# Adding the causal mask of the maxima tiles on VectorE instead of TensorE in the second attention

## The chip, the cores and the metric

The kernel runs on the 8 cores of one Trainium2 chip. Each core computes the first layers for one of four sequences (two cores share a sequence) and the last one for its half of the tokens, with no exchange between the cores. The metric is the device time of the slowest core in microseconds. TensorE (PE) multiplies and writes PSUM, VectorE (DVE) and ScalarE (ACT) read PSUM and SBUF, GpSimd (POOL) works in SBUF, and SyncE (SP) issues the loads. Each engine runs its own list of instructions in order, and waits on semaphores for the others.

## The reference

Two layers follow one another, each of an attention-like part and a feed-forward part with modulated normalisation in front. The change lies in the attention of the second layer, with 16 heads, a sequence of 1024 tokens here and 64 channels a head:

```python
Q = jnp.einsum('bmd,hdk->bhmk', x, P_q)
Kt = jnp.einsum('bmd,hdk->bhmk', x, P_k)
Vt = jnp.einsum('bmd,hdv->bhmv', x, P_v)
logits = jnp.einsum('bhmk,bhnk->bhmn', Q, Kt) * scale
causal = jnp.tril(jnp.ones((m, m), dtype=bool))
logits = jnp.where(causal[None, None], logits, -jnp.inf)
weights = jax.nn.softmax(logits, axis=-1)
o = jnp.einsum('bhmn,bhnv->bhmv', weights, Vt)
y = jnp.einsum('bhmv,hdv->bmd', o, P_o)
```

## The kernel before

The first layer's feed-forward part is an attention too (in the code `moe` is true for it, and `S` is `mo`); the second layer's attention is `S = at`, `moe` false. One code serves both. The second attention has 8 rounds, one for each pair of heads (h = 0, 1).

A softmax needs the largest logit of each query first. So the kernel computes the logits twice. Once with the queries on the partitions, only to find their maxima: these are the **maxima tiles** `x{h}{i}{f}`, for query block i (128 queries, 0 to 7) and key half f (512 keys). Tile (i, f) has n = min(512, 128 i + 128 - 512 f) columns, so there are 12 tiles a head, 24 a round. Eight a head end on the diagonal: (0,0), (1,0), (2,0), (3,0), (4,1), (5,1), (6,1), (7,1), with 128, 256, 384 and 512 columns twice; the four plain ones, (4,0) to (7,0), have 512. TensorE makes a tile with one product (L1464) and, on the diagonal, adds the mask to its last 128 columns with a second product, of an identity with the constant `mask_qk` (L1467). VectorE takes the maximum of each row (L1808).

The second time the logits come with the keys on the partitions, and this is the main stream of a round: 16 slots u, j = u // 2 the key block, h = u % 2. In slot u TensorE makes the scores s{u} (L1485, L1486 and a mask product L1489) into banks 2 and 3 (h = 0) or 4 and 5 (h = 1), ScalarE takes the exponential e{u} (L1663), GpSimd adds it to the running sums (L1743), and in each odd slot from 3 on TensorE multiplies the weights of an earlier j with V (w0 to w7, L1518, into banks 0 and 1). w7 ends the round; ScalarE then copies the result O (L1672).

The maxima of a round are found one round ahead, between the slots of the round before. The steps are: `qk` (projections of Q and K, L643 to L645; ScalarE copies the high parts, L1625 and L1626, and VectorE the low parts, the "split", L1792 and L1795), `twice` and `dup` (copies by ScalarE), `V` (L1458, copied by ScalarE), the 24 tiles, M (L1773, VectorE joins the maxima of the two key halves, after the last tile of a head), and `last` (a transpose of the maxima by TensorE, L1426, and on VectorE R, L1776, which writes them into rows 64 to 71 of QB). The scores s0 and s1 of the next round wait for R0 and R1. In slot 1 TensorE also sums the denominators of the round before (L1530), and VectorE divides in slot 3 (the norm, L1827).

The order is written out by hand: `SLOTS[False]` has one string for each slot, in three parts: what stands before the scores, what stands behind them, and what stands behind w. All four engines follow the same table, each doing its share of a step. `OPENING[False]` lists the same steps for round 0, which stand by themselves ahead of round 0, without scores between them. `bank_turns` gives each product its PSUM bank in turn: banks 6 and 7 in the first eight slots, from slot 8 on banks 2 and 4 as well (later scores of a head need only its other bank); before it writes, TensorE waits until the last holder of the bank has been read (`bank_free`).

## Time and profile before

| | us |
|---|---|
| median of 3 runs (1368.22 to 1369.15) | 1368.68 |
| profiled execution | 1368.31 |
| its span on the slowest core (core 4; the cores lie between 1361.7 and 1366.8) | 1366.8 |
| second attention: opening from about 814, rounds from 840.45 to 1113.55 | about 300 |

A row of a timeline has a start, a length, the engine, the line of the code, the operation, what is written and read, the shape, the count, and in brackets the idle time in front with the engine and line that ended it. Rows of several instructions are merged. Instructions of one engine are pipelined: a row can begin before the one in front of it has ended, so what an instruction costs its engine is the distance from start to start.

### The profile page before, as it was taken

Reading aid. Unit: us, or ns where it says so; the run is one execution under the profiler, and the core shown is the slowest. Engines: PE = TensorE matmul, PEld = TensorE weight load, DVE = VectorE, ACT = ScalarE, POOL = GpSimd, SP = SyncE. Lnnn points to the kernel's source line nnn. Section 1 sums busy time; section 2 is a strip of 40 time slices with the busy share of each in tenths; the row PEclk is TensorE's granted clock in tenths of the full one; section 3 lists DMA queues with packets and bytes.
Section 4 is the critical chain, followed back from the end, with each engine's and each line's share of the span. In section 5 each row is a group of like instructions: output and inputs, shape, how many; then the busy total and the mean of one; then the engine's idle time right before and its main releaser. Section 6 shows DMA issues by size and latency. Waiting matters only on the chain.

```text
span 1366.8 us, 20986 instructions; the slowest of 8 cores (1361.7 to 1366.8 us)
## 1 busy us (share of the span) xinstructions
PE 1165.7 (85%) x6008; PEld 664.2 (49%) x6008; DVE 906.1 (66%) x1346; ACT 662.8 (48%) x889; POOL 597.8 (44%) x493
## 2 busy tenths in 40 slices
PE   5769999989998647989989977999999996798767
PEld 2546767666666434555543334555555542122123
DVE  3878888888785368878864446667677634677222
ACT  3446666665655332355330024666666633276623
POOL 7746565655553234866830002666666660000000
PEclk9779999999999768999999998999999998599969
DMA  5000000000000100000000000000000020000000
GB/s 170 14 1 3 3 3 3 3 3 4 3 3 2 39 1 1 21 27 25 1 1 16 28 15 6 7 7 7 7 7 1 1 76 0 1 1 1 1 0 8
DMA packets 8747, 17.80 MB, mean 13 GB/s; under 512 B 3200, under 2 KB 5120, under 8 KB 8096
## 3 DMA queue, kind: packets, MB, share of 16 engines
q1 hardware_dynamic: 8640, 16.47, 3.9%
q8 instruction: 55, 0.90, 0.3%
q14 instruction: 52, 0.43, 0.1%
HBM read 15.81 MB, written 0.66 MB: 12 GB/s over the span
## 4 chain that ended last, share of the span: by engine, by line
PE 56%; DVE 17%; ACT 14%; issue 11%; POOL 1%; DVEq 1%; ACTq 0%; POOLq 0%
PE PS L1518 6%; PE PS L1573 5%; PE PS L1464 4%; PE PS L1485 4%; PE PS L1486 3%; DVE arena L1808 2%; PE PS L2046 2%; PE PS L2068 2%; PE PS L643 2%; PE PS L2032 2%; PE PS L1530 2%; DVE arena L2181 2%; PE PS L722 2%; PE PS L645 2%; PE PS L644 2%
## 5 line engine op out<-in xcount | busy, mean ns | idle before, releaser
L1743 POOL TENSOR_TENSOR arena<-arena 128x896 f32<-128x896 f32 (+6 forms) x154 | 201.1, 1321 | 60.9 <-ACT arena L1663 60.2
L1663 ACT ACTIVATE arena<-PS 128x1024 f32<-128x1024 f32 (+3 forms) x192 | 124.5, 650 | 196.6 <-PE PS L1489 97.3
L1808 DVE TENSOR_REDUCE arena<-PS 128x1 f32<-128x512 f32 (+3 forms) x288 | 150.6, 552 | 71.9 <-PE PS L1467 40.7
L1485 PE MATMUL PS<-QA,KA 128*128 128x512 f32 (+3 forms) x288 | 118.7, 413 | 2.7 <-DVE QB L1776 2.5
L1518 PE MATMUL PS<-arena 128*64 128x512 f32 (+3 forms) x576 | 114.0, 502 | 0.5 <-issue 0.3
L1464 PE MATMUL PS<-KA,QA 128*128 128x512 f32 (+3 forms) x288 | 101.8, 403 | 9.9 <-ACT QA L1634 7.1
L1739 POOL TENSOR_TENSOR arena<-arena,one_col 128x1024 f32<-128x1024 f32 x22 | 41.3, 1893 | 151.2 <-ACT arena L1663 88.3
L2181 DVE TENSOR_REDUCE arena<-PS 128x1 f32<-128x512 f32 x128 | 82.5, 686 | 27.5 <-PE PS L2046 26.7
L1486 PE MATMUL PS<-QB,KB 72*128 72x512 f32 (+3 forms) x288 | 100.7, 351 | 0.0
L1464 PEld LDWEIGHTS PS<-KA,QA 128*128 128x128 f32 x288 | 54.4, 198 | 56.9 <-issue 52.8
L1074 DVE TENSOR_TENSOR arena<-PS,arena 128x512 f32<-128x512 f32 x64 | 44.1, 689 | 55.1 <-PE PS L722 42.4
L1995 POOL TENSOR_TENSOR arena<-arena 128x512 f32<-128x512 f32 x4 | 5.1, 1274 | 172.2 <-ACT arena L2117 172.2
L2136 ACT ACTIVATE arena<-PS 128x1024 f32<-128x1024 f32 x64 | 64.4, 1023 | 26.8 <-PE PS L2057 26.6
L722 PE MATMUL PS<-arena 128*128 128x256 f32 x256 | 70.8, 399 | 7.2 <-ACT arena L907 4.2
L1866 DVE TENSOR_TENSOR arena<-arena,PS 128x1024 f32<-128x1024 f32 x36 | 43.6, 1220 | 46.6 <-PE PS L1562 38.7
L897 ACT ACTIVATE arena<-PS 128x512 f32<-128x512 f32 x64 | 38.1, 595 | 71.6 <-PE PS L710 58.0
L1485 PEld LDWEIGHTS PS<-QA,KA 128*128 128x128 f32 x288 | 57.5, 200 | 25.1 <-issue 23.1
L1573 PE MATMUL PS<-arena 128*128 128x512 f32 x128 | 66.1, 642 | 4.2 <-DVE arena L1866 4.2
L2046 PE MATMUL PS<-arena,scan_w 64*128 64x512 bf16 x128 | 47.9, 433 | 17.4 <-DVE arena L2181 17.2
L1086 DVE SCALAR_TENSOR_TENSOR arena<-arena,PS 64x64 f32<-64x64 f32 x192 | 53.8, 280 | 11.9 <-DVE arena L1086 0.5
L555 POOL TENSOR_TENSOR arena<-arena 128x1024 f32<-128x1024 f32 x16 | 38.0, 2373 | 52.7 <-DVE arena L1053 52.7
L1486 PEld LDWEIGHTS PS<-QB,KB 72*128 72x128 f32 x288 | 55.8, 194 | 2.3
(347 smaller groups left out, 2828.2 us busy)
## 6 DMA issues: line engine op xcount, KB each, us to landing
scan_w<-in_proj SPq DMA_DIRECT2D x3, 1024.0 KB, 13.7
arena<-in_moe_v SPq DMA_DIRECT2D x4, 512.0 KB, 4.7
arena<-in_moe_out SPq DMA_DIRECT2D x4, 512.0 KB, 4.6
scan_w<-in_ffn_experts SPq DMA_DIRECT2D x1, 2048.0 KB, 11.2
scan_w<-in_scan_out SPq DMA_DIRECT2D x1, 1024.0 KB, 18.7
arena<-in_att_qk SPq DMA_DIRECT2D x8, 128.0 KB, 2.1
arena<-in_mod SPq DMA_DIRECT2D x1, 768.0 KB, 7.5
xT<-in_x SPq DMA_DIRECT2D x1, 512.0 KB, 4.3
```

What stands on the lines that cost most here:

```text
L722: last = mm(bank(5)[:, 2 * P * k:2 * P * k + 2 * P], Bro[par][:, P * c:P * c + P], Cblk[:, c].rearrange("n h t -> n (h t)"), start=True, s ...
L1464: last = mm(B[:, 0:k1 - k0], QA[:, par, h, P * i:P * i + P], KA[:, par, h, k0:k1], start=True, stop=not diag, skip_group_check=True)
L1485: mm(o, KA[:, par, h, P * j:P * j + P], QA[:, par, h, q0:q1], start=True, stop=False, skip_group_check=True)
L1486: last = mm(o, KB[0:KR, par, h, P * j:P * j + P], QB[0:KR, par, h, q0:q1], start=False, stop=not diag, skip_group_check=True)
L1518: last = mm(bank(i)[64 * h:64 * h + 64, q0 - HALF * i:q1 - HALF * i], V1[:, par, j, h, :], Pq[:, j % 2, h, q0:q1], start=(j == 0), stop=(j ...
L1573: last = mm(bank(i), wo_e[:, r % 2, e, :], v2(masked[:, e % 2, :])[i], start=(n == 2), stop=(n == NOUT), skip_group_check=True)
L1663: act.activation(Pq[:, j % 2, h, P * j:T], bank(2 + 2 * h, 2)[:, P * j:T], ACT.Exp).then_inc(*S.s_act.step(f"e{u}"))
L1743: pool.tensor_tensor(acc[:, h, P * j:T], acc[:, h, P * j:T], Pq[:, j % 2, h, P * j:T], ALU.add).then_inc(*S.s_pool.step(f"a{u}", r))
L1808: dve.tensor_reduce(dst, B[:, 0:n], AX.X, ALU.max).then_inc(*S.m_dve.step(name, r))
L2046: mm(bank(6 + h), Qs[g][a][row, P * i:P * i + P], v2(Ks[g][a])[f][row], start=True, stop=True, tile_position=(64 * h, 0)).then_inc(*fm_pe. ...
L2136: act.activation(P4[:, k % 2, 2 * a:2 * a + 2].rearrange("p a t -> p (a t)"), bank(2 + 2 * a, 2), ACT.Exp).then_inc(*fa_act.step(f"e{u}"))
L2181: dve.tensor_reduce(mhalf[:, 2 * a + h, f, i:i + 1], bank(6 + h), AX.X, ALU.max).then_inc(*fm_dve.step(f"x{a}{n}{h}"))
```

## The change

In the second attention, for the tiles of round 1 and later, the mask product is left out. Instead VectorE adds `mask_qk` to the last 128 columns of the tile where it lies in PSUM, as a step of its own ("mask", named "m" and the tile's name) straight ahead of the maximum, which waits for it. Round 0, whose tiles are made in the opening, and the whole first attention keep the product. The tables `SLOTS[False]` and `OPENING[False]` are new. `bank_turns` also notes who holds each bank at the end of each round (`LEFT`), and s0 and s1 of every round, not of round 0 alone, wait for the last holders of their banks.

```diff
@@ -1154,6 +1154,8 @@
 
         def item_name(h, item):
 
+            if item[0] == "mask":
+                return "m" + item_name(h, item[1])
             return f"{item}{h}" if isinstance(item, str) else f"x{h}{item[0]}{item[1]}"
 
         def by_pool(item):
@@ -1191,22 +1193,22 @@
                 " | V71 | last1",
             ),
             False: (
-                " | qk0 twice0 | ",
-                " |  | V0",
-                " | x030 | ",
-                " | x040 x010 | x000",
+                " | qk0 | ",
+                " |  | twice0 V0",
+                " |  | ",
+                " | x030 x010 | x000 x040",
                 " | qk1 | ",
-                " | twice1 | ",
-                " |  | dup0 x020",
-                "x041 | x050 | ",
-                "x170 x051 x060 |  | ",
-                " | x061 x100 V1 x140 x120 x160 | x150",
-                "x110 | x071 | ",
-                " | x070 | x130 last0 x171",
+                " |  | dup0",
+                " | twice1 x060 | ",
+                " | x061 x051 | x041 x160",
                 " |  | ",
-                " | dup1 | x151",
-                " |  | x141 x161",
-                " |  | last1",
+                "x020 | x050 x120 V1 x150 x130 | ",
+                "x070 x170 x140 x071 |  | ",
+                " |  | x100 x171 x151",
+                " |  | ",
+                "dup1 x141 | x110 | ",
+                " |  | ",
+                " | x161 last0 | last1",
             ),
         }
         OPENING = {
@@ -1216,9 +1218,8 @@
                 "x160 x071 x061 x170 x140 last0 twice0 last1 V70 V71 V41 "
             ),
             False: (
-                "qk0 qk1 twice0 x040 x030 twice1 x020 x000 x130 V0 x140 x100 x051 x120 x110 x010 "
-                "V1 x050 x041 x070 x060 x150 x141 x160 dup0 x151 x071 x061 x171 dup1 x161 x170 "
-                "last0 last1 "
+                "qk0 qk1 x050 x030 x020 twice0 x000 x040 twice1 x140 V1 V0 x010 x120 x130 dup1 x141 dup0 "
+                "x110 x100 x150 x041 x060 x160 x051 x170 x061 x070 x151 x071 x161 x171 last0 last1 "
             ),
         }
         PLAN = {moe: [steps_of_slot(text) for text in SLOTS[moe]] for moe in (True, False)}
@@ -1239,7 +1240,7 @@
 
         def bank_turns(moe):
 
-            turns, holder, age = {}, {}, dict.fromkeys(range(8), -1)
+            turns, holder, age, left = {}, {}, dict.fromkeys(range(8), -1), {}
 
             def take(key, p, banks):
                 at = min(banks, key=lambda b: -2 if p >= 0 and b in (2, 4) and holder.get(b, (None, -1))[1] != p else age[b])
@@ -1248,6 +1249,7 @@
                     held = (f"e{6 + at // 4}", p)
                 turns[key] = at, held and held[0], held and held[1 if held[0][0] == "e" else 2]
                 holder[at] = evicted(*key[0:2], key[3]), p, key[2]
+                left[at, p] = holder[at][0], key[2]
                 age[at] = len(turns)
 
             for what, h, r in FIRST[moe]:
@@ -1264,10 +1266,10 @@
                         if what in ("qk", "last") or is_item(what):
                             for f in (0, 1) if what == "qk" else (None,):
                                 take((what, h, r, f), p, (6, 7, 2, 4) if u >= NT and what != "last" else (6, 7))
-            return turns
+            return turns, left
 
         ROUNDS = {True: 4, False: 8}
-        TURNS = {moe: bank_turns(moe) for moe in (True, False)}
+        TURNS, LEFT = ({moe: bank_turns(moe)[n] for moe in (True, False)} for n in range(2))
 
         def ends_of_tiles(moe):
 
@@ -1320,12 +1322,22 @@
 
                 return self.sem, self.place[name, r] if r >= 0 else 0
 
+        def masked_on_pe(moe, r):
+
+            return moe or r == 0
+
+        def on_diagonal(item):
+
+            return isinstance(item, tuple) and P * item[0] // HALF == item[1]
+
         def plan_dve(todo, moe):
 
             steps, sums = [], []
             for what, h, r in todo:
                 if what in ("dup", "twice", "V", "turn"):
                     continue
+                if on_diagonal(what) and not masked_on_pe(moe, r):
+                    steps.append((("mask", what), h, r))
                 steps += [(what, h, r)] + sums
                 if what == CLOSES[moe][h, r]:
                     steps.append(("M", h, r))
@@ -1461,9 +1473,9 @@
                     i, f = item
                     k0, k1 = HALF * f, min(HALF * f + HALF, P * i + P)
                     diag = k1 == P * i + P
-                    last = mm(B[:, 0:k1 - k0], QA[:, par, h, P * i:P * i + P], KA[:, par, h, k0:k1], start=True, stop=not diag,
-                              skip_group_check=True)
-                    if diag:
+                    last = mm(B[:, 0:k1 - k0], QA[:, par, h, P * i:P * i + P], KA[:, par, h, k0:k1], start=True,
+                              stop=not (diag and masked_on_pe(moe, r)), skip_group_check=True)
+                    if diag and masked_on_pe(moe, r):
                         last = mm(B[:, k1 - k0 - P:k1 - k0], identb, mask_qk, start=False, stop=True, skip_group_check=True)
                 last.then_inc(*S.m_pe.step(item_name(h, item), r))
 
@@ -1475,9 +1487,8 @@
                     for g in range(2) if r == 0 else (h,):
                         pe.wait_ge(*S.m_dve.upto(f"R{g}", r))
                         pe.wait_ge(*S.m_act.upto(f"kb{g}", r))
-                    if r == 0:
-                        for at in (2 + 2 * h, 3 + 2 * h):
-                            bank_handed_on(at)
+                    for at in (2 + 2 * h, 3 + 2 * h):
+                        bank_handed_on(at, r - 1)
                 pe.wait_ge(*(S.s_act.upto(f"e{u - 2}", r) if u >= 2 else S.s_act.before(f"e{14 + u}", r)))
                 for i, q0, q1 in causal(j):
                     o = bank(2 + 2 * h + i)[:, q0 - HALF * i:q1 - HALF * i]
@@ -1489,16 +1500,11 @@
                         last = mm(o[:, 0:P], identb, mask_kq, start=False, stop=True, skip_group_check=True)
                 last.then_inc(*S.s_pe.step(f"s{u}"))
 
-            def bank_handed_on(at):
-
-                held = [(what, h, f) for (what, h, r, f), (b, _, _) in TURNS[moe].items() if b == at and opening(what, h, r)]
-                if held:
-                    name = evicted(*held[-1])
-                    pe.wait_ge(*(S.m_act if name in ("V0", "V1") else S.m_dve).upto(name, 0))
-
-            def opening(what, h, r):
-
-                return (what, h, r) in FIRST[moe]
+            def bank_handed_on(at, p):
+
+                if (at, p) in LEFT[moe]:
+                    name, r = LEFT[moe][at, p]
+                    pe.wait_ge(*(S.m_act if name in ("V0", "V1") else S.m_dve).upto(name, r))
 
             def weighted(j, r, par):
 
@@ -1506,8 +1512,8 @@
                 if j == 0:
                     pe.wait_ge(*S.t_act.upto("ln", r - 1))
                     if r == 0:
-                        bank_handed_on(0)
-                        bank_handed_on(1)
+                        bank_handed_on(0, -1)
+                        bank_handed_on(1, -1)
                 if moe:
                     for h in range(2):
                         pe.wait_ge(*(S.v_pool.upto(f"aV{j}{h}", r) if j % 2 else S.m_dve.upto(f"sumV{j}{h}", r)))
@@ -1798,12 +1804,21 @@
 
             def maxima_item(item, h, r, par):
 
+                if item[0] == "mask":
+                    name = item_name(h, item[1])
+                    n = min(HALF, P * item[1][0] + P - HALF * item[1][1])
+                    block = bank_of(moe, item[1], h, r)[:, n - P:n]
+                    dve.wait_ge(*S.m_pe.upto(name, r))
+                    dve.tensor_tensor(block, block, mask_qk, ALU.add).then_inc(*S.m_dve.step("m" + name, r))
+                    return
                 B = bank_of(moe, item, h, r)
                 name = item_name(h, item)
                 dve.wait_ge(*S.m_pe.upto(name, r))
                 if not isinstance(item, str):
                     i, f = item
                     n = min(HALF, P * i + P - HALF * f)
+                    if on_diagonal(item) and not masked_on_pe(moe, r):
+                        dve.wait_ge(*S.m_dve.upto("m" + name, r))
                     dst = mhigh[:, h, i - 4:i - 3] if f else mcol[:, h, i:i + 1]
                     dve.tensor_reduce(dst, B[:, 0:n], AX.X, ALU.max).then_inc(*S.m_dve.step(name, r))
                 else:
```

## Rows read from the trace of the kernel before

**Rows 1.** The page, first part: busy us (share of the span) xinstructions.

```profile
PE 1165.7 (85%) x6008; PEld 664.2 (49%) x6008; DVE 906.1 (66%) x1346; ACT 662.8 (48%) x889; POOL 597.8 (44%) x493
```

**Rows 2.** Busy times of rounds 0 and 2: engines, clock, DMA share, GB/s.

```profile
840.45:876.13 35.68, 34.60 (x183) 20.69 (x183) 20.61 (x36) 19.92 (x31) 22.04 (x17) 0.94 0.01 1
...
911.48:946.91 35.43, 34.47 (x192) 19.81 (x190) 24.45 (x38) 22.79 (x34) 23.02 (x17) 1.00 0.03 6
```

**Rows 3.** TensorE's waits from 876.13 to 1053.3: us in total, times, longest.

```profile
PE PS L1426 <- DVE arena L1773: 3.4, 10, 0.5
```

**Rows 4.** Timeline of TensorE in round 2.

```profile
914.05 0.39 PE L1485 MATMUL PS<-QA,KA 128*128 128x512 f32 x1
...
914.51 0.23 PE L1489 MATMUL PS<-mask_kq,identb 128*128 128x128 bf16 x1
914.55 0.48 PE L1485 MATMUL PS<-QA,KA 128*128 128x512 f32 x1
914.87 0.40 PE L1486 MATMUL PS<-QB,KB 72*128 72x512 f32 x1
...
941.82 0.27 PE L1426 MATMUL PS<-ident,arena 128*8 128x128 f32 x1 [0.38 <-DVE arena L1773]
```

**Rows 5.** Timeline of VectorE outside the attentions: small operations.

```profile
72.63 0.47 DVE L1000 TENSOR_TENSOR arena<-arena,PS 128x128 f32<-128x128 f32 x2
...
1315.69 0.19 DVE L2283 TENSOR_TENSOR arena<-PS,small 128x32 f32<-128x32 f32 x1 [3.11 <-PE PS L2241]
1315.99 0.19 DVE L2286 TENSOR_REDUCE arena<-arena 128x4 f32<-128x32 f32 x1
```

**Rows 6.** VectorE by shape, 876.13 to 1053.3: busy, mean ns, idle before.

```profile
L1808 DVE TENSOR_REDUCE arena<-PS 128x1 f32<-128x512 f32 x60 | 41.3, 688 | 28.2 <-PE PS L1464 17.6 <-PE PS L1467 10.0
...
L1808 DVE TENSOR_REDUCE arena<-PS 128x1 f32<-128x128 f32 x20 | 5.8, 289 | 7.7 <-PE PS L1467 6.8
```

**Rows 7.** Timeline of VectorE in round 2.

```profile
928.54 0.68 DVE L1795 SCALAR_TENSOR_TENSOR QB<-PS,QA 64x512 fp32r<-64x512 f32 x1
...
930.89 0.69 DVE L1808 TENSOR_REDUCE arena<-PS 128x1 f32<-128x512 f32 x1 [0.75 <-PE PS L1464]
...
936.04 1.75 DVE L1808 TENSOR_REDUCE arena<-PS 128x1 f32<-128x512 f32 x3 [0.61 <-PE PS L1464]
...
940.83 0.84 DVE L1773 TENSOR_TENSOR arena<-arena 128x4 f32<-128x4 f32 x1
941.60 0.68 DVE L1808 TENSOR_REDUCE arena<-PS 128x1 f32<-128x512 f32 x1
942.31 1.22 DVE L1776 TENSOR_TENSOR QB<-PS,neg_delta 8x1024 fp32r<-8x1024 f32 x1
```

**Rows 8.** Timeline of TensorE in round 2: where s6, s7, x050 and s10 begin.

```profile
927.76 0.33 PE L1485 MATMUL PS<-QA,KA 128*128 128x128 f32 x1
...
929.54 0.31 PE L1485 MATMUL PS<-QA,KA 128*128 128x128 f32 x1
...
930.39 0.39 PE L1464 MATMUL PS<-KA,QA 128*128 128x512 f32 x1
...
938.12 0.42 PE L1485 MATMUL PS<-QA,KA 128*128 128x384 f32 x1
```

**Rows 9.** The chain that ended last, in round 2: start, us, what.

```profile
930.78 1.44 PE PS L1518 x8
```

**Rows 10.** Timeline of GpSimd in round 2.

```profile
939.70 1.96 POOL L1743 TENSOR_TENSOR arena<-arena 128x384 f32<-128x384 f32 x2 [2.51 <-ACT arena L1663]
```

**Rows 11.** Timeline of VectorE in the opening.

```profile
828.07 7.21 DVE L1808 TENSOR_REDUCE arena<-PS 128x1 f32<-128x512 f32 x16 [1.31 <-PE PS L1464]
...
837.34 0.16 DVE L1773 TENSOR_TENSOR arena<-arena 128x4 f32<-128x4 f32 x1
```

**Rows 12.** Timeline of TensorE at the end of the opening.

```profile
837.65 0.29 PE L1426 MATMUL PS<-ident,arena 128*8 128x128 f32 x1 [1.69 <-DVE arena L1773]
```

**Rows 13.** Busy times at the start of round 0, columns as in rows 2.

```profile
837.80:844.60 6.80, 4.29 (x11) 3.05 (x11) 2.08 (x2) 1.51 (x2) 0.48 (x1) 0.50 0.11 29
```

## The prediction

> **What bounds the kernel now.** First the page: TensorE is the busiest engine and VectorE the second [rows 1]. The change touches only the second attention, so next the busy times of its rounds, each cut at its first score product (L1485) [rows 2]. The first of the seven rounds that look ahead takes 35.68 us and an ordinary one 35.43. There TensorE is busy 34.5 us and VectorE 24.45. TensorE's waits, third, are small: 3.4 us in ten waits for M (L1773) over five rounds [rows 3]. So TensorE is the bound, and VectorE has 11 us to spare on average. The average misleads, because the slack is not where the new work goes: behind the second split VectorE takes 20 of the 24 tiles, and R0 at the round's end frees the next round's scores.
>
> **What the change removes.** 16 mask products (L1467) in each of seven rounds. Their price is not the 0.23 us of a mask's row, since rows overlap. Two 512-wide products take 0.46 us (914.05 to 914.51), 0.23 each; a mask is followed after 0.04 (914.51 to 914.55), and the product behind it takes 0.32 (to 914.87), 0.09 more [rows 4]. So a mask costs 0.13 us; I take half of that behind the four 128-wide tiles, which are too short to cover the next weight load anyway. 12 x 0.13 + 4 x 0.06 = 1.8 us a round. If nothing else held, 7 x 1.8 = 12.6 us would go: 1355.7, the lower end of everything.
>
> **What it adds.** 16 additions of 128x128 in PSUM a round on VectorE. None of its instructions in the trace writes PSUM. The nearest row is an addition of 128x128 that reads PSUM: two take 0.47 us [rows 5], and the 128-wide reduce 0.289 [rows 6]; I take 0.28. Bounds: 0.19, the pace of two such additions (0.47 less 0.28), and 0.42, what a 256-wide reduce comes to between 0.289 for 128 and 0.688 for 512 [rows 6], should reading and writing one bank take turns. Then the reduce waits for its own mask through a semaphore. A chain of tiny dependent operations shows that price: 1315.69 + 0.19 to 1315.99, 0.10 [rows 5]. Reduces that wait for nothing overlap: widths 512, 384 and 512 take 1.75 us [rows 7] where their durations sum to 1.93, so each starts 0.08 before the other's end and the pace is 0.61, 0.47, 0.34 and 0.21 by width. Whether a mask so overlaps the reduce before it is open. The two additions overlap by 0.09 [rows 5]; R behind a reduce starts 0.03 after it (941.60 + 0.68 to 942.31) [rows 7]. I take the overlap, as R is the one that writes other partitions than it reads; the other end is 0.11 a tile. A masked tile then costs 0.28 + 0.10 + pace: about 1.00, 0.86, 0.73, 0.60.
>
> The page "VectorE: DVE Perf Modes" of the Trainium skill (The DRAIN you can't avoid) measured that a semaphore after each operation "costs nothing extra". By it the 0.10 would go, and with it 1.1 us a round. The row of 0.10 is of this kernel and decides; the rule's way stands among the rivals.
>
> **The new table, walked through one round** (times from the round's first score product; old ones are trace times less 911.48). To the first tile behind the second split: TensorE does the same work as before less three masks, 0.3 us. Old s6 starts at 16.28 (927.76), the new at 16.0. s6 takes as long as s7, 0.85 (929.54 to 930.39), x060 0.24, s7 0.85 [rows 8]: x061 starts at 17.95. An unmasked 512-wide tile reached VectorE 0.50 after its start (930.39 to 930.89) [rows 7, 8]; x061 is narrower, 0.45: 18.40. The second split must be through by then. It ended at 17.74 (928.54 + 0.68) [rows 7] behind the norm (L1827), which begins up to 0.5 later now; if the split slips by all of that, x061 waits for its bank and comes at 18.8, and the next wait swallows it.
>
> The wait for x041: x061 and x051 hold VectorE to 19.99. On TensorE x051 needs the bank of x060, then comes w2, 1.44 us [rows 9], so x041 starts at 20.06 and arrives at 20.47: VectorE idles 0.5 us.
>
> From there VectorE always has its next tile: x041 0.60, x160 0.61, x020 0.86, x050 0.61, x120 0.86, x150 0.61, x130 1.00, three plain tiles 1.83, x071 1.00: 7.98, to 28.45. The reduce's end (0.08) and 0.10 put M0 at 28.63. M0 took 0.84 us before, where M's own price is 0.16 (837.34) [rows 11]; it ended at 941.67 as GpSimd's two additions ended, 939.70 + 1.96 = 941.66 [rows 7, 10]. Those additions came 1.6 us after s10 began (938.12) [rows 8]. In the new order s10 begins near 26.0, so they run from 27.6 to 29.6 and M0 falls in their middle: I keep 0.84, to 29.47. x100 0.60, x171 1.00, x151 0.73, x141 0.60, x110 0.73, x161 0.86: 4.52 less 0.08, 33.91. Then 0.18, M1 0.16, 0.03 and R0 1.22 [rows 7]: 35.50. s0 of the next round waits for R0 and starts 0.15 later, as the transpose did behind M (941.67 to 941.82) [rows 4]: **35.65 us against 35.43.** TensorE's saved time has become waits: last0, now in slot 15, needs the bank of x110 (about 1.4 us; w6, last1 and w7 queue behind it, and ScalarE's copy of O behind w7), last1 needs M1 (0.4), s0 needs R0 (0.7).
>
> **Moved steps.** dup0, twice0, twice1 and dup1 change places on ScalarE, which is busy 22.8 of 35.4 us [rows 2]; twice0 comes a slot later and so does x030, which needs it. SP's loads wait for last1 and V of two rounds back, a whole round ahead of their use; GpSimd's list moves nothing. s0 and s1 also wait for the last holders of their banks (x151, x141): VectorE does both before R0, so this costs nothing, and if they came later s0 would follow them.
>
> **Round 0 and the opening.** Round 0 has the same second half and is counted like the others; round 7 has no tiles. The opening keeps its masks on TensorE and only changes order. Before, VectorE once waited 1.31 us there, behind V0 [rows 11]; now V1 and V0 stand together behind the sixth tile. One more V lengthens the gap by 0 to 1.3 us; I take 0.6.
>
> **Sum:** 7 x 0.22 + 0.6 = 2.1 us on the profiled run of 1368.31 (span 1366.8 and 1.5 around it): 1370.4. That run lies 0.4 under the median 1368.68.
>
> **The rivals.** About 0.2% (2.7 us) is what a measurement of this kernel can tell from no change; the forecast lies 1.7 over the median, inside it.
>
> A. Masks are cheaper. If the additions take 0.19, or the wait costs nothing, the eleven masked tiles from x041 to R0 give back 11 x 0.10 = 1.1 us a round: 1370.4 - 7 x 1.1 = 1362.7; both together leave TensorE the bound, 1356 to 1358. For it: no row shows VectorE writing PSUM. Against: the 0.10. Chance 0.20. By the page named above it would be the first of these, 1362.7.
>
> B. M0 slips in between the two GpSimd additions, 0.84 - 0.16 = 0.7 us a round: 1365.5. It decides from 0.1 us of timing. 0.15.
>
> C. Masks are dearer: 0.42 for the addition, 11 x 0.14 = 1.5 us a round, or no overlap behind a reduce, 11 x 0.11 = 1.2: 1379 to 1381. R's row speaks for it, the additions' against. 0.18.
>
> D. The slower side by one mechanism: the waits at the round's end, 2.5 us within 4, cost TensorE its clock. In the opening a wait of 1.69 us [rows 12] stood just before 6.8 us granted 0.50, the lower level of 1.2 GHz [rows 13]; the rounds now show no such wait and 1.00 [rows 2, 3]. Round 0 began in those 6.8 us and its mean was 0.94, so the low start cost 0.06 x 35.68 = 2.1 us [rows 2]. With four of six later starts so, 1370.4 + 8.4 = 1379; it decides from the wait at last0. 0.15.
>
> That the change does nothing is excluded: products leave and additions come.
>
> **How the numbers follow.** The forecast has 0.32, and its own range is 1368 to 1373. Faster by 0.2%: A, half of B and 0.01 of the forecast, 0.29. Slower: C, D and 0.06 of the forecast, 0.39. Within: the rest, 0.32. The range drops the far half of A and the top of C and D: 1360 to 1382.
>
> **What would show it.** VectorE busy near 28.5 us a round; mask additions near 0.28 us and their reduce 0.10 behind; TensorE's longest waits at the transpose (L1426 now) of last0 and at the first score product behind R; a granted clock of 1.00 at the round starts. It is wrong if TensorE still waits nowhere over 0.5 us (A), if the additions take 0.4 (C), or if round starts show 0.50 (D).

## The result, and the profile after

The changed kernel took **1392.78 us** in the median, the kernel before 1368.45 beside it: ratio **1.0171**, 95% interval 1.0157 to 1.0186. The forecast was 1370.4 with a range up to 1382; it was wrong. (Medians are over all executions; ratios and intervals leave out those in which a die's clock was disturbed.) The profiled execution after took 1390.97 us, span 1389.3, on core 3; its lines stand 6 to 15 further down in the code: scores L1496, maxima tiles L1476, transposes L1438, M L1779, R L1782, reduces L1823, and the new mask addition L1812.

First the page's busy times. Then two rounds, cut at the first score product as in [rows 2], and the 6.83 us of one stretch at a low granted clock, as in [rows 13]:

```profile
PE 1170.6 (84%) x5896; PEld 667.6 (48%) x5896; DVE 932.6 (67%) x1458; ACT 664.5 (48%) x889; POOL 596.2 (43%) x493
```

```profile
879.81:916.15 36.34, 33.40 (x175) 19.35 (x175) 27.68 (x54) 22.95 (x35) 23.01 (x17) 0.98 0.03 7
916.15:955.22 39.07, 36.92 (x175) 21.21 (x175) 27.63 (x54) 22.50 (x35) 23.00 (x17) 0.89 0.02 5
915.00:921.83 6.83, 5.92 (x19) 3.90 (x15) 3.07 (x4) 3.95 (x6) 0.00 (x0) 0.50 0.13 31
```

Two losses show, and they are different. A round that begins at the full clock takes 36.34 us in place of 35.43. A round that begins at a granted clock of 0.50 (1.2 GHz) takes 38.1 to 39.4. Five of the seven round starts behind round 0 are like that: the stretches at 0.50 begin at 915.0, 952.5, 993.5, 1031.05 and 1106.1, and seven of the eight cores have the same pattern. What TensorE did ahead of 915.0 is this:

```profile
910.34 0.36 PE L1476 MATMUL PS<-KA,QA 128*128 128x256 f32 x1 [0.70 <-DVE arena L1823]
...
913.52 0.27 PE L1438 MATMUL PS<-ident,arena 128*8 128x128 f32 x1 [1.05 <-DVE PS L1812]
...
914.54 0.27 PE L1438 MATMUL PS<-ident,arena 128*8 128x128 f32 x1 [0.18 <-DVE arena L1779]
914.74 0.50 PE L1524 MATMUL PS<-arena 128*64 128x128 f32 x4
916.15 0.76 PE L1496 MATMUL PS<-QA,KA 128*128 128x512 f32 x1 [0.91 <-DVE QB L1782]
```

Before, TensorE waited for nothing over 0.5 us there [rows 3]; now x110, the transposes of last0 and last1, and s0 wait for 2.84 us within 6.5. The wait of 1.05 at last0 is for the bank of x110, whose reduce ended at 913.27; the view names the mask addition that was running then. Over the six rounds that follow round 0 its waits are (us in total, times, longest):

```profile
PE PS L1438 <- DVE PS L1812: 6.3, 6, 1.1
PE PS L1496 <- DVE QB L1782: 4.6, 5, 0.9
PE PS L1476 <- DVE arena L1823: 4.2, 6, 0.7
```

What it waits for is VectorE's chain. Its lines of this round, with GpSimd's one that matters, and the mask by shape (busy, mean ns, idle before):

```profile
898.26 0.30 DVE L1812 TENSOR_TENSOR PS<-PS,mask_qk 128x128 f32<-128x128 f32 x1 [0.21 <-PE PS L1476]
898.66 0.56 DVE L1823 TENSOR_REDUCE arena<-PS 128x1 f32<-128x384 f32 x1
...
900.35 0.30 DVE L1812 TENSOR_TENSOR PS<-PS,mask_qk 128x128 f32<-128x128 f32 x1 [0.40 <-PE PS L1476]
...
908.64 0.95 DVE L1779 TENSOR_TENSOR arena<-arena 128x4 f32<-128x4 f32 x1
...
914.24 0.16 DVE L1779 TENSOR_TENSOR arena<-arena 128x4 f32<-128x4 f32 x1
914.43 2.35 DVE L1782 TENSOR_TENSOR QB<-PS,neg_delta 8x1024 fp32r<-8x1024 f32 x2
```

```profile
907.61 1.96 POOL L1749 TENSOR_TENSOR arena<-arena 128x384 f32<-128x384 f32 x2 [2.79 <-ACT arena L1669]
```

```profile
L1812 DVE TENSOR_TENSOR PS<-PS,mask_qk 128x128 f32<-128x128 f32 x96 | 28.1, 293 | 28.4 <-PE PS L1476 28.1
```

A mask takes 0.29 us and its reduce starts 0.10 behind it (898.56 to 898.66). M0 took 0.95 and ended at 909.59, as GpSimd's additions ended at 909.57; M1, with GpSimd idle at that moment, took 0.16.

Added up on cores 3 (after) and 4 (before): the opening, from its first projection to s0, is 0.3 us longer, the seven rounds 15.8 (264.3 against 248.5), the last round 2.3, and 4.1 lies in front of and behind the second attention. That is the 22.5 us between the spans. The 4.1 is not shown to come of the change: in front and behind, the cores of one execution differ as much (after, the opening begins at 810.5 us on core 4 and at 817.9 on core 3).

### The profile page after: what moved, and what is told of

The parts are those of the page before. It is cut to its first block, busy times and chain, and to the rows that moved or that the text cites. A ratio compares the mean times of both kernels' runs of the same rounds, so it can differ in the third digit from the quotient of the medians.

```text
span 1389.3 us, 21118 instructions; the slowest of 8 cores (1380.2 to 1389.3 us)
## 1 busy us (share of the span) xinstructions
PE 1170.6 (84%) x5896; PEld 667.6 (48%) x5896; DVE 932.6 (67%) x1458; ACT 664.5 (48%) x889; POOL 596.2 (43%) x493
## 4 chain that ended last, share of the span: by engine, by line
PE 57%; DVE 16%; ACT 14%; issue 12%; DVEq 1%; POOL 1%; ACTq 0%; POOLq 0%
PE PS L1524 7%; PE PS L1579 5%; PE PS L1496 5%; PE PS L1476 4%; PE PS L1497 4%; PE PS L643 2%; PE PS L2061 2%; PE PS L2083 2%; PE PS L645 2%; PE PS L644 2%; PE PS L2047 2%; PE PS L1536 2%; DVE arena L2196 2%; PE PS L722 2%; DVE arena L1823 2%
## 5 line engine op out<-in xcount | busy, mean ns | idle before, releaser
L1823 DVE TENSOR_REDUCE arena<-PS 128x1 f32<-128x512 f32 (+3 forms) x288 | 151.4, 553 | 30.5 <-PE PS L1479 15.0
L1496 PE MATMUL PS<-QA,KA 128*128 128x512 f32 (+3 forms) x288 | 119.7, 417 | 8.3 <-DVE QB L1782 7.9
L1476 PE MATMUL PS<-KA,QA 128*128 128x512 f32 (+3 forms) x288 | 98.4, 399 | 14.0 <-ACT QA L1640 7.1
L1497 PE MATMUL PS<-QB,KB 72*128 72x512 f32 (+3 forms) x288 | 104.5, 364 | 0.0
L1476 PEld LDWEIGHTS PS<-KA,QA 128*128 128x128 f32 x288 | 53.0, 197 | 61.6 <-issue 58.1
L1496 PEld LDWEIGHTS PS<-QA,KA 128*128 128x128 f32 x288 | 59.1, 205 | 36.6 <-issue 33.4
L897 ACT ACTIVATE arena<-PS 128x512 f32<-128x512 f32 x64 | 38.1, 596 | 71.6 <-PE PS L710 58.0
L1798 DVE TENSOR_TENSOR KA<-PS,KA 64x512 fp32r<-64x512 f32 x48 | 33.3, 695 | 40.3 <-ACT KA L1631 39.3
```

The costliest lines, as they stand in the source:

```text
L1476: last = mm(B[:, 0:k1 - k0], QA[:, par, h, P * i:P * i + P], KA[:, par, h, k0:k1], start=True, stop=not (diag and masked_on_pe(moe, r)), s ...
L1496: mm(o, KA[:, par, h, P * j:P * j + P], QA[:, par, h, q0:q1], start=True, stop=False, skip_group_check=True)
L1497: last = mm(o, KB[0:KR, par, h, P * j:P * j + P], QB[0:KR, par, h, q0:q1], start=False, stop=not diag, skip_group_check=True)
L1823: dve.tensor_reduce(dst, B[:, 0:n], AX.X, ALU.max).then_inc(*S.m_dve.step(name, r))
```

## The experiments

All ratios are to the kernel before, run beside it. "Rounds" are those that look ahead, from s0 to s0.

**The two halves of the change.** The table alone, masks on TensorE:

```diff
         def masked_on_pe(moe, r):
-            return moe or r == 0
+            return True
```

> The new look-ahead table with its waits, and the masks as products on TensorE as before: the table alone. Theory (the masks on VectorE cost, the table does not): rounds of 35.3 to 35.7 us, clock 1.00 at their starts, 1366 to 1373 us. Rival (the new table's order puts too little behind VectorE's last reduces of a round, and would lose time with any masks): rounds of 36 us or more with stretches at 0.50 at their starts, 1380 us or more.

Measured: 1377.41 us, ratio 1.0045 [1.0017 to 1.0073]. Both theories are half right. Where the clock is full a round takes 35.4 to 35.7 us, so the table costs next to nothing in work; but three starts on six of the eight cores (four and five on the others) show 0.50 for 3.4 us, and those rounds take 37.1. With the new order R0 is the last thing VectorE does before s0, and TensorE waits for it even without masks (L1438 the transpose of last1, L1496 s0; last0 has no wait here):

```profile
907.97 0.27 PE L1438 MATMUL PS<-ident,arena 128*8 128x128 f32 x1 [0.55 <-DVE arena L1779]
908.17 0.44 PE L1524 MATMUL PS<-arena 128*64 128x128 f32 x4
909.69 0.47 PE L1496 MATMUL PS<-QA,KA 128*128 128x512 f32 x1 [1.08 <-DVE QB L1782]
```

In the kernel before, R0 was done at 943.53, 3.4 us ahead of s0 [rows 2, 7].

The masks alone: the two tables SLOTS and OPENING put back to those of before, the rest as changed.

> The table of the kernel before, and the masks of the maxima tiles on VectorE from round 1 on: the masks alone. Theory (the masks lengthen VectorE's work by about 3.2 us a round, and the new table only spreads it better): VectorE falls behind in the stretches that were full, rounds of 36.5 to 39 us, 1385 to 1405 us, not better than the changed kernel by more than 3 us. Rival (the new table is what costs): within 5 us of the kernel before, 1368 to 1373 us.

Measured: 1395.71 us, 1.0199 [1.015 to 1.0248], as the theory had it. The first round takes 37.6 us, the later ones 38.8 to 39.8 on most cores, with 0.50 at their starts. So the masks are the larger cost, and in the first round the new table takes back 0.8 us of it (36.8).

**Is it the clock?** Products that nobody reads fill TensorE's two longest waits, four ahead of last0's transpose and three behind w7:

```diff
+                        if not moe and r > 0 and h == 0:
+                            pe.wait_ge(*S.m_dve.upto("x151", r))
+                            filler(r, 4)
...
+            def filler(r, n):
+                for _ in range(n):
+                    mm(bank(2), QA[:, r % 2, 1, 0:P], KA[:, r % 2, 1, 0:HALF], start=True, stop=True, skip_group_check=True)
...
+                if not moe and p + 1 < S.n:
+                    filler(r + 1, 3)
```

> The changed kernel with seven idle products added on TensorE in each round after the first: four ahead of the transpose of last0, three behind w7, into the two banks of the tile buffer's pair that is free there; nothing reads them. Theory (VectorE sets a round of about 36.4 us, and its waits on TensorE at the round's end, 1.05 us ahead of last0's transpose and 0.91 us ahead of s0, cost TensorE its clock at five of seven round starts): the products fall into these waits at about 0.21 us each, the stretches at 0.50 go, every round takes 36.3 to 36.9 us, the eight rounds are 10 to 13 us shorter than the changed kernel's, and the time is 1379 to 1383 us. Rival (the clock falls by the way and VectorE's longer queue would hold these rounds at 38 to 39 us anyway): rounds stay at 38 to 39 us with the clock at 1.00, and the time stays within 2 us of 1391. Rival (the products delay the path): every round is 0.5 us longer or more than 36.4, and the gain is under 6 us.

Measured: 1375.75 us, 1.005 [1.0022 to 1.0077]. No round start behind round 0 shows 0.50 on any core. Two of its rounds, and TensorE's only wait there above 0.2 us (L1484 a maxima tile, L1833 a reduce):

```profile
879.55:916.04 36.49, 35.22 (x182) 20.49 (x182) 27.74 (x54) 22.99 (x35) 23.02 (x17) 1.00 0.02 6
...
1025.37:1061.92 36.55, 35.37 (x182) 20.53 (x182) 27.55 (x54) 23.01 (x35) 23.02 (x17) 1.00 0.02 6
```

```profile
PE PS L1484 <- DVE arena L1833: 4.2, 6, 0.7
```

More work on TensorE cut the loss against the kernel before from 24.3 to 7.8 us. The rounds sum to 255.4 us and the last takes 26.2, against 264.3 and 28.8: 11.4 us on one core was the clock. The medians lie 17.0 us apart, more than expected; of the rest, 2.2 us in the profiled executions lie behind the second attention (255.1 against 252.9), and core 4 of the changed kernel had seven stretches at 0.50, not five. This part was not followed up. What remains over before, 255.4 - 248.5 = 6.9 us, is seven times 1.0 at full clock, which the prediction had at 0.22.

**The 1.0 us a round.** R0 ended at 915.65, s0 began at 916.15, 0.50 later. On TensorE's queue four waits stand in front of s0 (R0, the scaled keys, the bank, e14); the trace shows them passed at 915.685, 915.791, 915.937 and 916.042, one behind the other though three had been met before. The first edit puts R's last:

```diff
-                    for g in range(2) if r == 0 else (h,):
-                        pe.wait_ge(*S.m_dve.upto(f"R{g}", r))
-                        pe.wait_ge(*S.m_act.upto(f"kb{g}", r))
+                    heads = range(2) if r == 0 else (h,)
                     for at in (2 + 2 * h, 3 + 2 * h):
                         bank_handed_on(at, r - 1)
+                    for g in heads:
+                        pe.wait_ge(*S.m_act.upto(f"kb{g}", r))
                 pe.wait_ge(*(S.s_act.upto(f"e{u - 2}", r) if u >= 2 else S.s_act.before(f"e{14 + u}", r)))
+                if u < 2:
+                    for g in heads:
+                        pe.wait_ge(*S.m_dve.upto(f"R{g}", r))
```

> The changed kernel with the waits ahead of the scores put in another order: the banks, the evictions and the scaled keys first, R last, so that three of four waits are over when R comes. In the changed kernel they run one behind the other after R, 0.106 us each. Theory: s0 starts 0.2 us instead of 0.50 us after R0 ends, each round is 0.3 us shorter at full clock, 2 to 3 us over seven rounds, and about as many stretches at 0.50 stay since the wait of 0.9 us only becomes 0.6: 1386 to 1390 us; if the shorter wait keeps the clock up somewhere, 2.3 us more for each start. Rival (the waits run ahead of time and cost nothing): no change within 0.7 us.

Measured: 1382.34 us, 1.009 [1.0054 to 1.0126]. On core 3, R0 runs from 907.03 for 1.21 us and s0 begins at 908.39, 0.15 behind it. A round that begins at the full clock takes 36.0, 0.32 less. Fewer and shorter stretches at 0.50 stay than expected, so the time fell by more than its 0.32 a round.

```profile
907.03 2.35 DVE L1785 TENSOR_TENSOR QB<-PS,neg_delta 8x1024 fp32r<-8x1024 f32 x2
```

```profile
908.39 0.64 PE L1499 MATMUL PS<-QA,KA 128*128 128x512 f32 x1 [0.61 <-DVE QB L1785]
```

The second edit gives M one source, in both attentions: a buffer that holds both halves side by side:

```diff
-                        dve.tensor_tensor(mcol[:, h, 4:NT], mcol[:, h, 4:NT], mhigh[:, h], ALU.max)
+                        dve.tensor_reduce(mcol[:, h, 4:NT], mpair[:, h].rearrange("t (f k) -> t k f", f=2), AX.X, ALU.max)
...
-                    dst = mhigh[:, h, i - 4:i - 3] if f else mcol[:, h, i:i + 1]
+                    dst = mcol[:, h, i:i + 1] if i < 4 else mpair[:, h, 4 * f + i - 4:4 * f + i - 3]
```

> The changed kernel with M (the closing maximum of a head, a 128x4 operation of two sources) as a reduce over a buffer that holds both halves, so that it has one source. In the changed kernel M0 took 0.95 us in the round that was read while an addition of GpSimd ran, and M1 about 0.2. Theory (M0 is held until GpSimd's addition ends, for its two sources, and lies on the chain of a round's end): M0 takes 0.2 to 0.3 us, R0 ends 0.6 us earlier, the wait ahead of last0's transpose falls from 1.05 to about 0.4, rounds at full clock take 35.7 us in place of 36.4, and fewer stretches at 0.50 stay: 1376 to 1386 us. Rival (M0 is long for another reason, so a reduce is as long): 0.8 us or more, 1390 us or more.

Measured: 1381.4 us, 1.0092 [1.0077 to 1.0106]. Every M takes 162 to 166 ns, and rounds that begin at the full clock 35.6 to 35.7. This was right, but four to six stretches at 0.50 stay, as the next kernels explain: last0's wait is not for M0.

Both edits together, with the idle products and without:

> The changed kernel with three edits together: the idle products on TensorE in the round's waits, R's wait last ahead of the scores, and M as a reduce of one source. Theory (the loss is a clock lost at round starts, 0.3 us of serial waits and 0.6 us of a blocked M0 in each round): no stretch at 0.50 at a round's start, rounds of 35.4 to 35.8 us, within 3 us of the kernel before, 1366 to 1371 us. Rival (what is left over the kernel before, 0.95 us a round, is VectorE's longer queue and not these two): rounds stay at 36.0 us or more, 1373 us or more.

> The changed kernel with M as a reduce and R's wait last, without the idle products. Theory: rounds of 35.3 to 35.5 us where the clock is full; the waits at the round's end, about 0.5 us ahead of last0's transpose and 0.3 to 0.6 us ahead of s0, still cost the clock at two to four of seven starts, 1.6 to 3 us each: 1369 to 1377 us, against 1366.6 with the products. Rival (the waits are now too short to matter): no stretch at 0.50, 1365 to 1368 us, and the idle products were not needed.

Measured: with them 1366.55 us, 0.9989 [0.9976 to 1.0002], the kernel before again, rounds of 35.3 to 35.5, no 0.50 at a round's start. Without them 1378.55, 1.0077 [1.0053 to 1.01], three to five stretches at 0.50 a core. The two differ by 12 us in nothing but products that nobody reads and the wait in front of the first four. The time without them lies above the range expected. The waits that are left there (L1438 last0, L1499 s0):

```profile
PE PS L1438 <- DVE PS L1816: 6.3, 6, 1.1
PE PS L1499 <- DVE QB L1786: 3.9, 7, 0.6
```

The expectation that last0's wait would halve was a miss: it is as long as in the changed kernel, since last0 waits for a tile's bank to be read, which M does not hold. Behind these two waits the clock still fell. Which of them it takes is not shown: the idle products filled both together, and with the table alone the clock fell without a wait at last0.

**Was TensorE the bound before?** If a product taken off TensorE is worth 0.13 us, a few masks where VectorE idles must gain. On the table and the waits of before, seven early tiles:

```diff
+        ON_DVE = 'x030 x010 x000 x020 x041 x051 x061'.split()
-        def masked_on_pe(moe, r):
-            return moe or r == 0
+        def masked_on_pe(moe, r, item, h):
+            return moe or r == 0 or item_name(h, item) not in ON_DVE
```

> The table and the waits of the kernel before; only the masks of seven early tiles (x030, x010, x000, x020, x041, x051, x061) go to VectorE, where it idles for 0.5 to 1.4 us between its reduces in the kernel before; the nine others stay products on TensorE. Theory (a mask is free on VectorE where it idles, and costs where its queue is full, in the last ten us of a round): TensorE loses seven products of about 0.11 us a round, and rounds take 34.7 to 35.4 us, clock 1.00 at their starts: 1362 to 1368 us. Rival (any mask on VectorE delays its chain to M0): rounds over 35.6 us, 1370 us or more.

Measured: 1.0013 [0.9989 to 1.0036] (median 1373.54): nothing. Rounds of 35.6, as the rival had it, and one of 35.0. That one is a look at M0 by itself: same kernel, same work, but here M0 came between GpSimd's two additions, which took 2.17 us together in place of 1.96. The first two lines are M0 in an ordinary round and in that one, then both rounds, 35.59 and 34.96:

```profile
974.09 0.85 DVE L1783 TENSOR_TENSOR arena<-arena 128x4 f32<-128x4 f32 x1
...
1009.69 0.16 DVE L1783 TENSOR_TENSOR arena<-arena 128x4 f32<-128x4 f32 x1
```

```profile
944.57:980.16 35.59, 34.71 (x186) 19.69 (x184) 25.81 (x45) 22.79 (x34) 22.80 (x17) 1.00 0.03 7
980.16:1015.12 34.96, 34.46 (x185) 19.64 (x183) 24.96 (x45) 22.79 (x34) 22.92 (x17) 1.00 0.03 7
```

So the same seven masks, and then more and fewer, with M as a reduce and R's wait last:

> As the kernel with seven masks on VectorE and the table of before, with M as a reduce of one source (in both attentions) and R's wait last ahead of the scores. Theory: M0 takes 0.2 to 0.3 in place of 0.85 us, which is 0.6 us less of the dense stretch in which VectorE closes head 0; rounds take 34.4 to 35.2 us; 1358 to 1366 us, 1 to 4 us under the kernel with seven masks alone. Rival (TensorE's own work bounds these rounds, not VectorE's end): the same as seven masks alone within 1 us.

> As the kernel with seven masks, M as a reduce and R's wait last, with three masks more on VectorE: x100, x120 and x110, which stand in the ninth and tenth slots of the table of before, ahead of the dense stretch. Theory (a mask is free as long as VectorE idles in its slot, and these stand where its idle time ends): within 0.3 us a round of seven masks, 1361 to 1366 us. Rival (each mask off TensorE is worth 0.11 us): 34.6 us a round, 1361 us or less. Rival (each mask in VectorE's dense stretch costs its 0.39 us): 35.5 us or more a round, 1368 us or more.

> The same with all sixteen masks on VectorE, on the table of before. Theory: nine masks more in the dense stretch; rounds of 36 to 36.8 us at full clock (the masks alone with the old M and waits had 37.0 to 37.6), with some round starts at 0.50, 1374 to 1390 us. Rival (with M cheap the masks cost nothing): within 3 us of seven masks, 1360 to 1366 us.

> The kernel before, table and masks on TensorE as they are, with only M as a reduce of one source (both attentions) and R's wait last ahead of the scores: what is left of the better kernel with seven masks when no mask goes to VectorE. Theory (M and the waits free VectorE's end of a round, after which TensorE's own work bounds it, and the seven products of some 0.11 us are the rest): rounds of 35.0 to 35.3 us, 1364 to 1367 us, between the kernel before and the one with seven masks. Rival (M and the waits give it all): 34.9 us, 1363 us, as with seven masks. Rival (they give nothing without the masks): 35.4 us, 1368 us.

> As the kernel with M as a reduce, R's wait last and all masks on TensorE (34.72 us a round), but with the masks of x030, x010 and x000 on VectorE, in the third and fourth slots, where it idles 0.8 to 1.4 us ahead of each tile. Theory (VectorE waits for TensorE there and has no queue, so a mask there delays only its own tile, and three products leave TensorE): between 34.5 and 34.75 us a round, within 1.5 us of 1361.5. Rival (TensorE's products are the bound): 0.3 to 0.4 us a round less, 1358.5 to 1359.5 us. Rival (any mask on VectorE delays a round): 34.85 us or more, 1362.5 us or more.

| masks on VectorE, table of before | ordinary round, us | median, us | ratio [95%] |
|---|---|---|---|
| none | 34.72 | 1361.54 | 0.9939 [0.9925 to 0.9954] |
| 3 | 34.72 | 1362.48 | 0.9955 [0.9938 to 0.9971] |
| 7 | 34.90 | 1363.27 | 0.9963 [0.9948 to 0.9978] |
| 10 | 35.26 | 1365.98 | 0.9981 [0.9962 to 0.9999] |
| 16 | 38.5 to 39.7 | 1395.12 | 1.0183 [1.0165 to 1.0201] |

No mask moved off TensorE gains. I had expected seven to beat none; it is the other way. Ten cost 0.36 us a round more than seven, a little over the 0.3 expected at most. Sixteen were still dearer than expected: the first round takes 37.7 us and every start after it shows 0.50. And M alone, on the kernel before and nothing else:

> The kernel before with M as a reduce of one source (both attentions) and nothing else. Theory (M0, held by GpSimd's addition for 0.84 us where its own price is 0.16, lies on VectorE's chain, and that chain and not TensorE's products sets the round): 0.7 us a round less, rounds of 34.7 to 34.8 us, 1361 to 1364 us, the same as with the waits reordered too. Rival (the order of the waits is part of it): 34.9 to 35.2 us, 1363 to 1366 us. Rival (TensorE's products are the bound): 35.2 us or more, 1367 us or more.

Measured: 1361.16 us, 0.9962 [0.9944 to 0.998], the theory's number. An ordinary round is 34.72 us, the same as with the waits reordered; their order adds nothing to a round here. Both kernels without masks on VectorE beat the kernel before and the changed one. M0 in this one, with GpSimd's additions running from 939.53 to 941.49 beside it, and two rounds, of this kernel and of the one with three masks:

```profile
940.66 0.16 DVE L1773 TENSOR_REDUCE arena<-arena 128x4 f32<-128x8 f32 x1
```

```profile
911.31:946.04 34.73, 34.19 (x193) 19.72 (x191) 23.47 (x38) 22.83 (x34) 23.02 (x17) 1.00 0.02 7
```

```profile
908.99:943.71 34.72, 34.34 (x190) 19.70 (x188) 23.83 (x41) 22.80 (x34) 22.86 (x17) 1.00 0.03 7
```

Three products fewer, the same round, and TensorE is *busier*, 34.34 against 34.19. A first part of the answer shows at x040 and x010, two products in one row, first with the masks on TensorE, then with them on VectorE:

```profile
920.12 0.51 PE L1464 MATMUL PS<-KA,QA 128*128 128x512 f32 x2
```

```profile
917.71 0.90 PE L1479 MATMUL PS<-KA,QA 128*128 128x512 f32 x2
```

0.39 us more, which is a mask's 0.29 and the 0.10 behind it. x010 needs the bank of x030, and the mask keeps that bank on VectorE for so much longer. The wait lies inside a row that counts as busy, so no view of waits names it.

The second part is that nothing saved this early reaches the round's end. x041 begins 17.89 us into the round with the masks on TensorE and 17.86 with three on VectorE, and from there the two kernels run within 0.03 us of each other. In both, x041 follows VectorE's second split, and the split follows the norm. The norm's length differs, its end does not:

```profile
923.22 2.96 DVE L1828 TENSOR_TENSOR arena<-arena 128x1024 f32<-128x1024 f32 x1
```

```profile
921.50 2.32 DVE L1850 TENSOR_TENSOR arena<-arena 128x1024 f32<-128x1024 f32 x1
```

It ends 14.86 and 14.83 us into the round, both times 1.08 us behind the end of an addition of GpSimd (at 925.09 and 922.74). GpSimd's additions follow the sum in slot 1 with no gap of more than 0.08 us up to there, and the three products stand behind that sum, so leaving them out did not move this end. Like M0, the norm has two sources; no run gives it another form.

## Why the prediction was wrong, step by step

**The step that failed: a full clock at the round starts.** The sum took that clock as full and left the loss to rival D, at a chance of 0.15; five of seven starts showed 0.50, and this was the main term. The prediction's walk had 1.4, 0.4 and 0.7 us of waits for last0, last1 and s0 within 4 us, had seen a wait of 1.69 us stand in front of a stretch at 0.50, and still expected 1.00 at the round starts, because the kernel before had no waits there. Its price, 2.1 us a start, was about right (11.4 us of clock for five starts, 2.3 each). That the wait at last0 decides is not borne out: with the table alone last0 had no wait, last1 and s0 waited for 0.55 and 1.08 us, and three starts showed 0.50. What was wrong is the chance. A forecast whose own working puts 2.5 us of waits in front of a round's start should have carried the clock in its sum. D with its four starts gave 1379; of the rest up to 1391 a fifth start is 2.3, the next point about 5, and 4.1 lies in front of and behind the second attention, where the change is not shown to be the cause.

**The term that was mis-sized: 0.22 us a round, measured 0.9 to 1.0.** The walk itself held well, in us from the round's first score product:

| | predicted | measured |
|---|---|---|
| x061 on VectorE | 18.40 | 18.45 |
| x041 on VectorE | 20.47 | 20.54 |
| M0 begins | 28.63 | 28.83 |
| M0 takes | 0.84 | 0.95 |
| R0 ends | 35.50 | 35.84 |
| s0 | 35.65 | 36.34 |

Half of the error is the last line: 0.15 became 0.50. The prediction said that s0's added bank waits cost nothing, as VectorE is through with both banks ahead of R0. They are met by then, but still each is passed after R0's; with R0's wait last, s0 came 0.15 behind R0 exactly. The other half is small: 0.07 to x061 and x041, 0.13 over the tiles up to M0, 0.11 in M0, 0.03 behind it.

**A and C fall.** The mask took 0.29 us (0.28 taken, 0.19 and 0.42 bounds) and overlaps the reduce ahead of it by 0.08; its reduce starts 0.10 later. The Trainium skill's page "VectorE: DVE Perf Modes" (The DRAIN you can't avoid), by which a semaphore costs nothing extra, would have made that 0.10 zero; the trace differs here (0.10 behind the mask's end). **B did not happen:** M0 took 0.93 to 0.98 us in all seven rounds. But one round of the kernel with seven masks shows that it is what its price said: 0.63 us.

**The premise, TensorE as the bound, was too strong.** No run won any of the 1.8 us a round: with M freed, the kernel takes 34.72 us a round with all sixteen products and 34.72 with three fewer. A row that counts as busy can hold a wait for a bank (0.39 us above), so 34.5 of 35.4 us [rows 2] did not prove the bound; nor did the prediction ask which of the sixteen products stand ahead of the wait for the second split. What products behind x041 would be worth without a mask on VectorE is not shown. What the kernel before could win lay in a row that the prediction read correctly and took as fixed: M0 at 0.84 [rows 7], 0.16 by itself [rows 11], ending with GpSimd's addition [rows 10]. Freed, it gave all of its 0.7 us a round. The Trainium skill's page "SBUF — State Buffer" (SBUF: two separate sides) has the reason: a VectorE operation with two SBUF inputs and a GpSimd operation that reads SBUF exclude each other for a whole instruction. The traces agree: M with two sources ended with the addition (909.59 against 909.57), with one source it took 0.16 while an addition ran.

**Smaller steps.** VectorE's busy time was 27.7 us a round, 28.5 predicted. The longest waits stood at last0 and s0, as the prediction said they would, and also 0.70 at x110, which it did not have. The opening cost 0.3 us up to s0, where 0.6 was taken.

**Left open.** What sets the 34.72 us of a round once M is freed: up to x041 it is GpSimd's additions, the norm and the split, as read above; behind x041 no run shows it. And why two round starts of the changed kernel, at 879.81 and 1070.88, keep their clock where the others lose it.

## What to carry to other kernels

An engine at 97% busy is not shown to be the bound: take a few of its instructions away and see, because waits for a buffer can sit inside its rows. Take them from several places, because a saving ahead of another engine's chain only lengthens the wait for it. When a forecast's own walk moves a chain's end to a stage boundary, so that TensorE stands still there more than once, put the price of a low granted clock into the sum, not among the rivals; here it was more than half of the loss, and work that nobody reads bought it back. Look for small operations that take several times their own price (M0, 0.16 against 0.95) on the chain that closes a stage: another form of the same operation gave 0.7 us a round, where the change lost.

## What the runs showed of the hardware that was not expected

- Waits in a row on TensorE's queue are passed one by one, 0.105 to 0.107 us each ahead of s0 (once 0.146), even when they were met before; with the late one last, 0.32 us a round came back.
- A 128x4 maximum on VectorE took 0.16 us as a reduce of one source, whatever GpSimd did, and 0.16 to 0.98 with two sources in the changed kernel.
- In the kernel without idle products TensorE waited about 1.05 us for last0 and up to 0.6 us for s0 at a round's end, and three to five stretches a core showed 0.50; seven products of 0.21 us in those waits, and no round start showed it.
- An addition of 128x128 that reads and writes PSUM takes 0.29 us on VectorE, as long as a 128-wide reduce of it.
